# Moving the refinement of an inverse square root from VectorE to GpSimd in a pipelined conv and token kernel

### Which function is being tuned?

```python
def _ln_c(v, eps=1e-06):          # the same over channels for tokens, eps=1e-05
    m = jnp.mean(v, axis=-1, keepdims=True)
    s = jnp.var(v, axis=-1, keepdims=True)
    return (v - m) / jnp.sqrt(s + eps)

# conv block: 1x1 conv 128->64, bn, relu; 3x3 grouped conv (32 groups), bn, relu; 1x1 conv 64->128, bn; relu(h + identity)
x = x + _L0_conv_ref(_ln_c(x), ...)             # x is (32, 56, 56, 128) f32
t = _to_tokens(x)
t = t + _L0_ffn_ref(_ln_t(t), ...)              # argmax of nibbles, two small 3-layer nets, one-hot of the rounded result
x = _from_tokens(t, x)
```

### What does the change do?

The three operations of the Newton step leave VectorE's order, which keeps only the reciprocal; GpSimd does the step in four operations at the head of `scales`, each waiting for the one before. Of the operations of `scales` that follow, two change places. The waits of the readers are recounted, and VectorE's next reciprocal waits until GpSimd is through with the last one.

```diff
-N_LN = N_VAR + 4
-N_RS = 3
+N_LN = N_VAR + 1
+N_NEWTON = 4
+N_RS = N_NEWTON + 3
...
                 def scales(n):
                     w = n % RING
+                    k = N_RS * n
                     pool.wait_ge(ln_steps, N_LN * (n + 1))
...
+                    nc.gpsimd.tensor_tensor(half_sq[:], inv[:], inv[:], ALU.mult).then_inc(rs_steps, 1)
+                    pool.wait_ge(rs_steps, k + 1)
+                    nc.gpsimd.tensor_tensor(near_one[:], half_sq[:], veps[:, w], ALU.mult).then_inc(rs_steps, 1)
+                    pool.wait_ge(rs_steps, k + 2)
+                    nc.gpsimd.tensor_scalar(near_one[:], near_one[:], -0.5, 1.5, ALU.mult, ALU.add).then_inc(rs_steps, 1)
+                    pool.wait_ge(rs_steps, k + 3)
+                    nc.gpsimd.tensor_tensor(rs_sb[:, w, 0], near_one[:], inv[:], ALU.mult).then_inc(rs_steps, 1)
                     nc.gpsimd.tensor_scalar(rs_sb[:, w, 3]..., stats[:, w, :, 0:NJ, 1], -1.0, 1.0, ...).then_inc(rs_steps, 1)
+                    pool.wait_ge(rs_steps, k + N_NEWTON + 1)
+                    nc.gpsimd.tensor_tensor(rs_sb[:, w, 1], rs_sb[:, w, 0], rs_sb[:, w, 3], ALU.mult).then_inc(rs_steps, 1)
                     nc.gpsimd.tensor_scalar(rs_sb[:, w, 2], rs_sb[:, w, 0], 1.0, 1.0, ALU.mult, ALU.add).then_inc(rs_steps, 1)
-                    pool.wait_ge(rs_steps, N_RS * n + 1)
-                    nc.gpsimd.tensor_tensor(rs_sb[:, w, 1], rs_sb[:, w, 0], rs_sb[:, w, 3], ALU.mult).then_inc(rs_steps, 1)
...
-                def inverse(n, part):
...
-                        nc.vector.scalar_tensor_tensor(half_sq[:], inv[:], -0.5, inv[:], ALU.mult, ALU.mult)...
-                        nc.vector.tensor_tensor(near_one[:], half_sq[:], veps[:, w], ALU.mult)...
-                        nc.vector.scalar_tensor_tensor(rs_sb[:, w, 0], near_one[:], 1.5, inv[:], ALU.add, ALU.mult)...
+                def inverse(n):
+                    dve.wait_ge(std_ready, n + 1)
+                    if n >= 1:
+                        dve.wait_ge(rs_steps, N_RS * (n - 1) + N_NEWTON)
+                    nc.vector.reciprocal(inv[:], std[:]).then_inc(ln_steps, 1)
```

More of the change, by code:

```diff
@@ L727, in scales @@
                     w = n % RING
+                    k = N_RS * n
                     pool.wait_ge(ln_steps, N_LN * (n + 1))
+                    old = n - RING - BEHIND
+                    if old >= 0:
+                        pool.wait_ge(base_act_ready, sum(base_tiles(n) for n in range(old + 1)))
+                    nc.gpsimd.tensor_tensor(half_sq[:], inv[:], inv[:], ALU.mult).then_inc(rs_steps, 1)
[5 more added lines that the diff above has]
+                    nc.gpsimd.tensor_tensor(rs_sb[:, w, 0], near_one[:], inv[:], ALU.mult).then_inc(rs_steps, 1)
                     nc.gpsimd.tensor_scalar(rs_sb[:, w, 3].rearrange("p (n j) -> p n j", n=2), stats[:, w, :, 0:NJ, 1], -1.0, 1.0,
                                             ALU.mult, ALU.mult).then_inc(rs_steps, 1)
+                    pool.wait_ge(rs_steps, k + N_NEWTON + 1)
+                    nc.gpsimd.tensor_tensor(rs_sb[:, w, 1], rs_sb[:, w, 0], rs_sb[:, w, 3], ALU.mult).then_inc(rs_steps, 1)
                     nc.gpsimd.tensor_scalar(rs_sb[:, w, 2], rs_sb[:, w, 0], 1.0, 1.0, ALU.mult, ALU.add).then_inc(rs_steps, 1)
-                    pool.wait_ge(rs_steps, N_RS * n + 1)
-                    nc.gpsimd.tensor_tensor(rs_sb[:, w, 1], rs_sb[:, w, 0], rs_sb[:, w, 3], ALU.mult).then_inc(rs_steps, 1)
                 def base_pool(g, part):
@@ L926, in features @@
                     if part == 0:
-                        dve.wait_ge(ln_steps, N_LN * (g + BEHIND + 1))
+                        dve.wait_ge(rs_steps, N_RS * (g + BEHIND) + N_NEWTON + 1)
                         nc.vector.tensor_tensor(tvar[:], veps[:, w, NJ:], rs_sb[:, w, 0, NJ:], ALU.mult).then_inc(feat_steps, 1)
-                        dve.wait_ge(rs_steps, N_RS * (g + BEHIND + 1))
                         nc.vector.tensor_tensor(cen[:], o_sb[:, v, :, 45:47], each(rs_sb[:, w, 3, NJ:], 2), ALU.add).then_inc(feat_steps, 1)
@@ L1018, in _ @@
                     if step < FILLED:
[L1019 to L1022, removed]
+                        at(step - 3, GROUPS + BEHIND, inverse)
                         at(step - 2, GROUPS, stats1, 0)
@@ L1033, in _ @@
                         at(step - 7, 1, split_layer0)
-                        at(step - 3, GROUPS + BEHIND, inverse, 0)
+                        at(step - 3, GROUPS + BEHIND, inverse)
                         at(step - 12, GROUPS, post, 6)
                         at(step - 2, GROUPS, stats1, 1)
-                        at(step - 3, GROUPS + BEHIND, inverse, 1)
                         at(step - 12, GROUPS, post, 7)
-                        at(step - 3, GROUPS + BEHIND, inverse, 2)
                         at(step - 9, GROUPS, features, 3)
-                        at(step - 3, GROUPS + BEHIND, inverse, 3)
                         at(step - 12, GROUPS, post, 8)
```

### Where does the old version spend its time?

One profiled execution on the slowest core, in us unless ns is written; L12 is line 12 of the kernel. 1 busy time (PEld: TensorE's weight loads), 2 busy tenths in 40 slices (PEclk: granted clock), 3 DMA queues, 4 the chain that ended last, 5 costly groups with the idle time before them and its releaser, 6 DMA issues.

```text
span 177.9 us, 4385 instructions; the slowest of 8 cores (172.6 to 177.9 us)
## 1 busy us (share of the span) xinstructions
PE 158.3 (89%) x1410; PEld 90.8 (51%) x1410; DVE 146.4 (82%) x642; ACT 115.4 (65%) x237; POOL 95.8 (54%) x221
## 2 busy tenths in 40 slices
PE   7729879987999999999999999999999999869850
PEld 3224432543455564647555565654656575746620
DVE  0386596689798979797998989797899898999982
ACT  3035974558597969689596969767686546445620
POOL 8466542315414839093763919377455362729940
PEclk9975978999999999999999999999999999999996
DMA  4990472053132312225250312204031202022234
GB/s 107 255 298 15 75 231 57 2 156 126 33 95 67 109 46 60 89 107 156 103 161 0 125 36 102 53 4 158 2 125 28 107 4 103 0 107 103 103 128 184
DMA packets 6582, 16.98 MB, mean 95 GB/s; under 512 B 928, under 2 KB 2848, under 8 KB 6560
## 3 DMA queue, kind: packets, MB, share of 16 engines
q1 hardware_dynamic: 6416, 16.56, 29.6%
q10 hardware_dynamic: 144, 0.15, 0.5%
HBM read 7.13 MB, written 6.42 MB: 76 GB/s over the span
## 4 chain that ended last, share of the span: by engine, by line
PE 72%; DVE 10%; ACT 6%; issue 4%; DMA 3%; POOL 3%; DVEq 0%; POOLq 0%; ACTq 0%
PE p L398 21%; PE pm L469 15%; PE p L415 12%; PE pt L356 6%; PE p L373 6%; PE ph L455 5%; PE p L486 4%; DMA x_sb<-x_dram 3%; ACT h_sb L585 3%; POOL z_sb L760 2%; PE ph L432 1%; PE pt L500 1%; ACT zt_sb L559 1%; DVE o_sb L1011 1%; DVE stats L849 1%
## 5 line engine op out<-in xcount | busy, mean ns | idle before, releaser
L746 POOL TENSOR_SCALAR o_sb<-o_sb,rs_sb 128x128 f32<-128x128 f32 x88 | 47.0, 546 | 0.0
L729 POOL TENSOR_SCALAR rs_sb<-stats 128x14 f32<-128x14 f32 x19 | 4.5, 238 | 69.4 <-DVE rs_sb L896 69.4
L469 PE MATMUL pm<-h_sb,late_sb 123*126 123x256 f32 (+1 forms) x168 | 39.3, 357 | 1.7 <-ACT h_sb L639 1.2
L398 PE MATMUL p<-win,late_sb 128*32 128x448 f32 x336 | 39.4, 560 | 1.3 <-issue 1.3
L631 ACT ACTIVATE h_sb<-ph 123x512 f32<-123x512 f32 (+1 forms) x39 | 20.3, 520 | 18.4 <-PE ph L455 18.2
L760 POOL TENSOR_SCALAR z_sb<-x_sb,rs_sb 128x128 f32<-128x128 f32 x60 | 30.2, 516 | 2.7 <-POOL rs_sb L733 2.7
L469 PEld LDWEIGHTS pm<-h_sb,late_sb 123*126 123x126 f32 x168 | 26.3, 189 | 5.6 <-issue 1.7
L849 DVE BATCH_NORM_STATS2 stats<-x_sb 128x6 f32<-128x256 f32 x56 | 21.8, 411 | 5.8 <-DMA x_sb<-x_dram 5.6
L585 ACT ACTIVATE h_sb<-p,bn_bias,bn_scale 64x448 f32<-64x448 f32 x28 | 20.2, 721 | 9.7 <-PE p L398 9.1
L415 PE MATMUL p<-w_sb,h_sb 128*64 128x128 f32 x392 | 24.5, 276 | 1.0 <-ACT h_sb L585 0.9
L415 PEld LDWEIGHTS p<-w_sb,h_sb 128*64 128x64 f32 x392 | 21.1, 137 | 5.4 <-ACT h_sb L585 4.4
(11 more groups left out here) (93 smaller groups left out, 229.3 us busy)
## 6 DMA issues: line engine op xcount, KB each, us to landing
x_sb<-x_dram SPq DMA_DIRECT2D x14, 448.0 KB, 4.2
out_dram<-o_sb SPq DMA_DIRECT2D x14, 448.0 KB, 2.5
win<-win SPq DMA_DIRECT2D x24, 114.0 KB, 3.0
late_sb<-late_dram SPq DMA_DIRECT2D x1, 544.0 KB, 9.6
win<-win SPq DMA_DIRECT2D x4, 85.5 KB, 2.6
early_sb<-early_dram ACTq DMA_DIRECT2D x1, 145.0 KB, 6.2
```

The costliest lines, as they stand in the source:

```text
L398: last = nc.tensor.matmul(p2[32 * b:32 * b + 32, 0:NH].rearrange("p (k a) -> p k a", k=NK), v2_sb[:, h, dx + 1, HALF * o:HALF * o + HALF], ...
L469: last = nc.tensor.matmul(ph1[0:UNITS * U1, first:first + n], l1_sb[:, p], h0_sb[:, c, n * p:n * p + n], start=(p == 0), stop=(p == 1))
L746: last = nc.gpsimd.tensor_scalar(o_sb[:, v, j], o_sb[:, v, j], rs_sb[:, w, 2, NJ + j:NJ + j + 1], rs_sb[:, w, 1, NJ + j:NJ + j + 1], ALU.m ...
```

### What were the times without the change?

| what | value |
|---|---|
| median of 3 runs | 178.62 us |
| profiled execution, its time and the span of its slowest core | 179.67 us, 177.9 us |
| spans of the 8 cores | 172.6 to 177.9 us |
| busy: TensorE, VectorE, ScalarE, GpSimd | 158.3, 146.4, 115.4, 95.8 us |
| chain that ended last: TensorE, VectorE, ScalarE, GpSimd | 72%, 10%, 6%, 3% |
| VectorE idle before the reciprocal (L883), for the square root | 15.4 us, 17 times |
| GpSimd idle before `scales` (L729), for the Newton result (L896) | 69.4 us, 19 times |

### What did the forecast say?

TensorE was taken to bound the middle, the round's chain the filling steps, and VectorE the draining steps from about 151 to 165 us. Terms +0.9 and -0.5 us gave about +0.4 us, 179.0 us, range 178.0 to 180.3 us.

### Did it help?

The kernel now needs 0.76% more time.

The changed kernel took 180.56 us (median of 10 runs) against 179.49 us for the kernel before on the same chips (10 runs): ratio 1.0076, with a 95% interval of 1.0044 to 1.0108, or 0.8 to 1.9 us more. The spans of its cores in the profiled execution are 174.9 to 178.8 us, before 172.6 to 177.9 us.

The account below looks back on a forecast made before the run.

Parts of the forecast that it names:

- The middle costs nothing: Middle, 90 to 120 us: TensorE has no gap and VectorE waits for the square root, so no change either way.
- Two filling rounds on the chain, 0.45 us each: Filling steps: rounds of groups 0 and 3, before the convolutions, lengthen; with perhaps part of a third, +0.9 us.
- The draining steps give back 0.5 us: Draining steps, VectorE the limit from about 151 to 165 us: two rounds, six Newton operations leave it, -0.5 us.
- A lower granted clock as the way to 181 us: Filling steps: TensorE idles longer, clock stays low one more stage, some +2 us; slower by over 1% had chance 0.16.

### Why was the prediction wrong?

The prediction put the time at 179.0 us, +0.4 us, by a cost of 0.9 us in the filling steps and a gain of 0.5 us in the draining ones. The measured time is 180.56 us, outside its range of 178.0 to 180.3 us, and +0.8 to +1.9 us against the kernel before on the same chips. The direction and the place were right; both terms were mis-sized. Of the 1.56 us between forecast and measurement, 0.87 us is not the change at all: the kernel before took 178.62 us in the three runs that the forecast started from, and 179.49 us over ten. The other 0.67 us (1.07 us measured, 0.4 us forecast) is the change's.

**The main cause of the slowdown** is that in the filling steps GpSimd does one thing after another. Before, VectorE began to refine the next round's inverse root while GpSimd still normalised a group, and GpSimd waited only 0.53 us for the rest; now the four operations, 1.08 us, stand in GpSimd's own order behind the normalisation. With the Newton step of the first four rounds alone on GpSimd the kernel took 180.55 us, ratio 1.0055 (1.0024 to 1.0086), to be held against 1.0076 for the whole change. With the step of the other fifteen rounds alone on GpSimd the ratio was 1.0013 (0.9976 to 1.0050).

**The middle costs nothing: right.** TensorE is busy 30.00 of 30 us from 90 to 120 us before and after, and VectorE's 27.07 us there became 26.17 us to no effect. Only just behind the filling steps is there a small cost that the prediction did not have: from the first matmul of the 3x3 convolution (conv2) to its last 16, the fastest core needs 120.1 us whenever the late rounds are on GpSimd and 119.6 to 119.9 us otherwise. On the slowest core it does not show (121.1 us before and after).

**Two filling rounds on the chain, 0.45 us each: the step that failed.** It had two faults. First, the size. The prediction's own terms, 1.12 less 0.62 us, give 0.50 us for a round and not 0.45. Measured, a round with an idle GpSimd grew by 2.27 - 1.71 = 0.56 us: 0.43 us up to the first of the operations that were GpSimd's before, and 0.13 us in these, as in their new order no other operation stands between the offset and the product that waits for it. Second, the count. Two rounds is what the chain of the slowest core shows, whose TensorE ran at a low granted clock and paced rounds 1 and 2 itself. And the sum let GpSimd start each step as soon as the reciprocal is ready, which holds only where GpSimd is idle then. On cores at full clock it is not. With a few extra matmuls of ones that held the clock at 1.00 from 10 to 30 us on all cores, in the changed kernel and in the kernel before alike, the period of a filling round went from 3.51 to 4.07 us, and the time from the first statistics to the first conv2 from 17.5 to 19.3 us (medians of eight cores). There the change cost 179.03 - 177.16 = 1.87 us.

**On the slowest core** of the profiled executions the sum came nearer to the forecast: its first conv2 moved by 27.35 - 26.09 = 1.26 us, of which 0.13 us is a later first reciprocal, and the draining steps gave 0.33 us back. The rest of the loss, up to the measured 1.1 to 1.4 us, goes with the other cores, which lost more (core 0: span 172.7 us before, 176.7 us after), so that more of the eight can be the last. Core 2, the second longest at 178.6 us, shows one more cost of GpSimd's order: its reciprocal was ready at 8.42 us, but GpSimd was folding the batch norm until 9.16 us, and the first round took 2.88 us for 1.71 us. How much of the rest is which was not separated.

**The draining steps give back 0.5 us: right in kind, too large.** It is 27.52 - 27.19 = 0.33 us from the last 16 matmuls of conv2 to the last operation, and much the same with only the late rounds on GpSimd. Of the two rounds, the first gave little: there the residual addition also waits for TensorE. The timeline has it, VectorE on core 1 before:

```profile
150.64 0.24 DVE L883 RECIPROCAL inv<-std 128x14 f32<-128x14 f32 x1 [0.43 <-ACT std L653]
...
152.64 1.08 DVE L904 TENSOR_TENSOR z_sb<-p,z_sb 128x896 f32<-128x896 f32 x1
```

and after:

```profile
151.90 0.24 DVE L894 RECIPROCAL inv<-std 128x14 f32<-128x14 f32 x1 [0.37 <-ACT std L654]
...
153.79 1.09 DVE L902 TENSOR_TENSOR z_sb<-p,z_sb 128x896 f32<-128x896 f32 x1
```

From reciprocal to addition it went from 2.00 to 1.89 us, 0.11 us for three operations of 0.08 us; the matmuls that the addition reads end at 153.77 us. By the next reciprocal even that is gone: 11.47 us from the last 16 conv2 matmuls before, 11.55 us after. So what came back came with the last round.

**A lower granted clock as the way to 181 us: present, but not the main cause.** Some cores did lose the clock (core 0: 0.993 before, 0.982 after), and in the profiled execution four cores besides the slowest needed 121.0 to 121.4 us from the first conv2 to its last 16 matmuls, where before only the slowest needed 121.1 us and the others 119.8 to 120.2 us. But the slowest core's clock hardly moved: 0.962 and 0.963 in the profiled executions. Holding the clock up in the filling steps of both kernels made both faster and the gap wider. What the lost clock of the other cores adds to the time of the slowest was not separated.

### What carries over to other kernels?

Work handed to an engine that is "mostly idle" must be laid beside what that engine does at that very moment: here GpSimd was 54% busy on average, but in the filling steps of a core at full clock it waited only 0.53 us of each 3.51 us, and the four operations need 1.08 us, of which the other engine had hidden a part under GpSimd's own work. When eight cores run the same program, read the chain on a fast core as well as on the slowest, since a change that costs nothing under the slow core's limit can still lift all the others up to it. This pipeline, whose middle is full on TensorE, gained nothing there from relieving VectorE; what counted were the rounds of the filling and the draining steps.

### What did the hardware show beyond the forecast?

The granted clock in the filling steps depends on small shifts. Core 0 held 1.00 from 24 to 30 us before. After, TensorE waits longer for GpSimd (1.28 us ahead of the transposes of group 3, for 0.62 us) and is busy 3.02 us from 18 to 24 us, for 4.78 us. Then the windows view has this for core 0, with the granted clock as the third number from the end:

```profile
24.00:30.00 6.00, 6.00 (x40) 2.12 (x38) 2.79 (x9) 2.28 (x3) 3.08 (x11) 0.75 0.25 67
```

Its first 24 matmuls of conv2 took 3.36 us for 2.46 us. A clock of 0.75 over six microseconds is a stretch at 1.2 GHz and the rest at 2.4 GHz. The Trainium skill, "TensorE: Matmul & The Clock Gate", section "HAM oscillation — how this bites in real kernels", describes a TensorE that waits for its data and falls back to the half-rate clock; this trace agrees with it here, though no single wait of TensorE between 12 and 24 us was longer than 1.28 us.

Four matmuls that feed nothing, three ahead of the first group and one after the third, took the kernel before from 179.14 to 177.16 us, ratio 0.9893 (0.9856 to 0.9930), more than the studied change moved. Counted from its first statistics, the longest core of the profiled executions needed 169.3 us for 171.0 us.

GpSimd's small operations do not always take the same time: one of the new ones (L738, 128x14 in and out) takes 0.21 us in the filling steps of the changed kernel, where VectorE's statistics run beside it, and 0.32 us in the two late rounds on core 1, where four or five small operations of VectorE do. That these lengthen it was not tried.
